# First block of a token-conditioning and expert kernel: loads regrouped on one queue, LoRA tables loaded third, output copy moved to ScalarE's queue

### What is the reference?

```python
# x: (2, 1024, 256) = 2048 tokens of 256; 8 experts of hidden size 512, 2 chosen per token, LoRA rank 16
def cond(x, ...):
    h = _ln(_ln(x, pw_g[path], pw_b[path]), cp_g[c], cp_b[c])      # gathered gains and shifts
    t = _ln(x, tm_g[c], tm_b[c])
    m, n, r = (x + _mlp_ln(state, W1, b1, W2, b2, g, b)[:, None, :] for three small networks)
    s = _ln(x, ms_g[mask], ms_b[mask])
    w = softmax(aw)
    cat = concatenate([w[0]*h, w[1]*t, w[2]*m, w[3]*n, w[4]*r, w[5]*s], -1)
    return _mlp_ln(cat, int_W1, int_b1, int_W2, int_b2, int_g, int_be)
def ffn(xf, ...):
    scores = softmax(xf @ Wg.T); top 2 experts, weights normalized to gates
    h1 = xf W1 + (xf A1) B1 + b1;  h3 = xf W3 + (xf A3) B3 + b3
    g = silu(h1) * h3
    y_e = g W2 + (g A2) B2 + b2
    return sum over the chosen experts of gate * y_e
out = x + ffn(cond(x))
```

### What was edited?

Five parts. (1) The inputs of the small networks are laid out with their second weights last, and loaded in two pieces: 800 columns early, 1536 columns of `W2` (768 KB) after the gather of the path rows and the first piece have landed. (2) The later loads of block 0 all go to SyncE's queue, in a new order: `int_W2`, networks' `W2`, the LoRA tables, x tiles 2 to 5, the rest of `int_W1`, `int_W2T`, the first turned x, the rest of the one-hot ids. (3) VectorE, ScalarE, GpSimd and TensorE do the setup in another order: the centring of `int_W2` and the splitting of the shift table stand before the products of block 0, `networks_layer1` directly behind the first turn of x, the filling matmuls `keep_busy` are gone, and `lora(0)` stands behind `layer2(0)`. (4) The rest of the turned x is loaded behind the writes of `lora_d`, and the first weights of expert 1 directly behind it. (5) The copy of x to the output is issued by ScalarE in block 3 in place of SyncE during expert 1.

```diff
+            sp.dma_start(net[:, 0:NET_W2], a.net[:, 0:NET_W2]).then_inc(S.net_in, 16)
             sp.dma_start(int_w1, ...).then_inc(S.w1_in, 16)
-            sp.dma_start(net, a.net).then_inc(S.net_in, 16)
             sp.wait_ge(S.path_in0, 16 * KB)
+            sp.wait_ge(S.net_in, 16)
+            sp.dma_start(int_w2v[:, :, 0:D], ...).then_inc(S.int_w2_in, 16)
+            sp.dma_start(net[:, NET_W2:], a.net[:, NET_W2:]).then_inc(S.net_in, 16)
+            sp.dma_start(lora_f, a.lora).then_inc(S.lora_in, 16)
+            sp.dma_start(xt_v[:, KB:3 * KB, :], x_v[:, KB:3 * KB, :]).then_inc(S.x_third, 16)
             sp.dma_start(int_w1x, ...).then_inc(S.w1x_in, 16)
-            sp.dma_start(xt_v[:, KB:3 * KB, :], x_v[:, KB:3 * KB, :]).then_inc(S.x_third, 16)
+            sp.dma_start(int_w2T, ...).then_inc(S.w1x_in, 16)
             sp.dma_start(xT[:, 0:2], xT_v[:, 0:2]).then_inc(S.xT_first, 16)
-            sp.dma_start(int_w2v[:, :, 0:D], ...).then_inc(S.int_w2_in, 16)
-            sp.dma_start(int_w2T, ...).then_inc(S.int_w2_in, 16)
+            sp.dma_start(ids_i[0:ROWS, FIRST_IDS:], a.onehot_ids[:, FIRST_IDS:]).then_inc(S.onehot_ids_rest, 16)
...
-            sp.dma_start(xT[:, 2:], xT_v[:, 2:]).then_inc(S.xT_rest, 16)
             for src, parts in ((lora_h, high), (lora_l, low)):
                 for q, columns in parts:
                     sp.dma_start(lora_d[:, q, :, columns], src[:, columns]).then_inc(S.lora_d_out, 16)
+            sp.dma_start(xT[:, 2:], xT_v[:, 2:]).then_inc(S.xT_rest, 16)
+            load_weights(1, (0,))
             sp.wait_ge(S.lora_d_out, 16 * 7)
...
-                load_weights(e, (0,))
+                if e > 1:
+                    load_weights(e, (0,))
...
-                if e == 1:
-                    sp.dma_start(out[0:T, :], a.x).then_inc(S.out_in, 16)
-                    sp.dma_start(out[T:T + PAD, :], a.x[0:PAD, :]).then_inc(S.out_in, 16)
@@ GpSimd
+            pool.wait_ge(S.v, 6)
+            pool.tensor_tensor(v_rs, v_ve, minus_half[:, 0:3 * NBATCH], ALU.pow).then_inc(S.v_rstd, 1)
             lora_low(0)
             lora_low(1)
             lora_low(2)
-            pool.wait_ge(S.v, 6)
-            pool.tensor_tensor(v_rs, v_ve, minus_half[:, 0:3 * NBATCH], ALU.pow).then_inc(S.v_rstd, 1)
+            rstd_h(1)
             lora_low(3)
             gather_path(2)
-            rstd_h(1)
@@ ScalarE
             xhat(0)
-            act.wait_ge(S.path_in0, 16 * KB)
-            act.dma_start(lora_f, a.lora).then_inc(S.lora_in, 16)
-            act.dma_start(ids_i[0:ROWS, FIRST_IDS:], ...).then_inc(S.onehot_ids_rest, 16)
+            copy_xT(0)
             act.wait_ge(S.shift_in, 16)
             ...
-            copy_xT(0)
-            hhat(0)
             act.wait_ge(S.mlp_h_ps, 1)
             ...
+            hhat(0)
             copy_hT(0)
             ...
-            act.wait_ge(S.w1x_in, 16)
-            act.activation(wx, int_w1x[:, 0:DC, :], ACT.Copy, scale=mixw[:, 2:3]).then_inc(S.wx, 1)
             act.wait_ge(S.lora_scaled, 2)
             for half in (slice(0, LORA // 2), slice(LORA // 2, LORA)):
                 act.copy(lora_h[:, half], lora_f[:, half]).then_inc(S.lora_hi, 1)
+            act.wait_ge(S.w1x_in, 32)
+            act.activation(wx, int_w1x[:, 0:DC, :], ACT.Copy, scale=mixw[:, 2:3]).then_inc(S.wx, 1)
...
                 variance(b - 1)
+                if b == 3:
+                    act.dma_start(out[0:T, :], a.x).then_inc(S.out_in, 16)
+                    act.dma_start(out[T:T + PAD, :], a.x[0:PAD, :]).then_inc(S.out_in, 16)
@@ VectorE
             shift_h(0)
+            networks_mix()
+            center_w2()
             keep_shift()
-            networks_mix()
+            split_shift()
+            networks_add()
             products_h(0)
+            split_rest(slice(SHIFT, NTAB), 1, NKIND + 1)
+            networks_center()
             dve.wait_ge(S.x_third, 16)
             stats_x(1, 3)
-            networks_add()
             moments_x(1, 3)
+            networks_variance()
             ...
-            networks_center()
             shift_x(1, 3, 2)
-            center_w2()
-            networks_variance()
+            networks_scale()
             scale_h(1)
-            networks_scale()
-            split_shift()
             stats_h(1)
             moments_h(1)
+            shift_h(1)
             dve.wait_ge(S.x_rest, 16)
             stats_x(3, 5)
-            shift_h(1)
@@ TensorE
             transpose_x(0)
+            networks_layer1()
             ...
             transpose_h(0)
-            networks_layer1()
+            networks_layer2()
             gains_h(0)
             pe.wait_ge(S.shift_f, 1)
-            product_terms(0, 0, networks_layer2)
-            networks_sum(mlp_v, 16, 3)
-            product_terms(0, 1)
-            networks_sum(mlp_sq, 24, 5)
+            product_terms(0, 0, lambda: networks_sum(mlp_v, 16, 3))
+            product_terms(0, 1, lambda: networks_sum(mlp_sq, 24, 5))
...
             gate_weights()
-            keep_busy(ps_hT, 6)
             networks_bias()
...
-            lora(0)
             transpose_h(1)
             layer2(0)
+            lora(0)
             gains_h(1)
             lora(1)
```

More of the change, by code:

```diff
@@ L75 @@
 NET_INT, NET_W1 = NET_B1 + 3 * DC, NET_B1 + 4 * DC
-NET_W2 = NET_W1 + 3 * D
-NET_ROWS = NET_W2 + 3 * DC * D
-NET = NET_ROWS + 3 * 3 * DC
+NET_ROWS = NET_W1 + 3 * D
+NET_W2 = NET_ROWS + 3 * 3 * DC
+NET = NET_W2 + 3 * DC * D
 ds = bass.ds
@@ L191, in build @@
         int_b1 = net[:, NET_INT:NET_W1]
-        mlp_w1 = net[:, NET_W1:NET_W2].rearrange("p (k n) -> p k n", k=3)
+        mlp_w1 = net[:, NET_W1:NET_ROWS].rearrange("p (k n) -> p k n", k=3)
         mlp_b2, mlp_g, mlp_be = (net[:, NET_ROWS + n * 3 * DC:NET_ROWS + (n + 1) * 3 * DC]
                                  for n in range(3))
-        mlp_w2 = net[:, NET_W2:NET_ROWS].rearrange("p (k c n) -> p k c n", k=3, c=DC)
+        mlp_w2 = net[:, NET_W2:NET].rearrange("p (k c n) -> p k c n", k=3, c=DC)
         shift_Z = wl[:, NET:NET + DC * NKIND * ROWS].rearrange("p (c k r) -> p c k r", c=DC, k=NKIND)
@@ L331, in _ @@
             sp.dma_start(xt_v[:, 0:KB, :], x_v[:, 0:KB, :]).then_inc(S.x_first, 16)
+            sp.dma_start(net[:, 0:NET_W2], a.net[:, 0:NET_W2]).then_inc(S.net_in, 16)
             sp.dma_start(int_w1, a.int_W1[:, 0:3 * DC * D].rearrange("p (c n) -> p c n", n=D)).then_inc(S.w1_in, 16)
-            sp.dma_start(net, a.net).then_inc(S.net_in, 16)
             sp.wait_ge(S.path_in0, 16 * KB)
+            sp.wait_ge(S.net_in, 16)
+            sp.dma_start(int_w2v[:, :, 0:D], a.int_W2.rearrange("p (c n) -> p c n", c=DC)).then_inc(S.int_w2_in, 16)
+            sp.dma_start(net[:, NET_W2:], a.net[:, NET_W2:]).then_inc(S.net_in, 16)
+            sp.dma_start(lora_f, a.lora).then_inc(S.lora_in, 16)
+            sp.dma_start(xt_v[:, KB:3 * KB, :], x_v[:, KB:3 * KB, :]).then_inc(S.x_third, 16)
             sp.dma_start(int_w1x, a.int_W1[:, 3 * DC * D:].rearrange("p (c n) -> p c n", n=D)).then_inc(S.w1x_in, 16)
-            sp.dma_start(xt_v[:, KB:3 * KB, :], x_v[:, KB:3 * KB, :]).then_inc(S.x_third, 16)
+            sp.dma_start(int_w2T, a.int_W2T.rearrange("p (c n) -> p c n", c=DC)).then_inc(S.w1x_in, 16)
             sp.dma_start(xT[:, 0:2], xT_v[:, 0:2]).then_inc(S.xT_first, 16)
-            sp.dma_start(int_w2v[:, :, 0:D], a.int_W2.rearrange("p (c n) -> p c n", c=DC)).then_inc(S.int_w2_in, 16)
-            sp.dma_start(int_w2T, a.int_W2T.rearrange("p (c n) -> p c n", c=DC)).then_inc(S.int_w2_in, 16)
+            sp.dma_start(ids_i[0:ROWS, FIRST_IDS:], a.onehot_ids[:, FIRST_IDS:]).then_inc(S.onehot_ids_rest, 16)
             def load_weights(e, parts):
@@ L681, in _ @@
             xhat(0)
-            act.wait_ge(S.path_in0, 16 * KB)
-            act.dma_start(lora_f, a.lora).then_inc(S.lora_in, 16)
-            act.dma_start(ids_i[0:ROWS, FIRST_IDS:], a.onehot_ids[:, FIRST_IDS:]).then_inc(S.onehot_ids_rest, 16)
+            copy_xT(0)
             act.wait_ge(S.shift_in, 16)
@@ L967, in center_w2 @@
             def center_w2():
-                dve.wait_ge(S.int_w2_in, 32)
+                dve.wait_ge(S.int_w2_in, 16)
                 rows = [(int_w2v[:, c, 0:D], P) for c in range(DC)] + [(gain_f[:, B2, :], ROWS)]
@@ L986, in split_shift @@
                 dve.tensor_tensor(gain_r[:, 0:2, :], gain_f[:, SHIFT:, :], gain_tab[:, SHIFT:, :], sub).then_inc(S.tab_r, 1)
-                split_rest(slice(SHIFT, NTAB), 1, NKIND + 1)
             def gate_table():
@@ L1445, in networks_layer2 @@
             def networks_layer2():
+                pe.wait_ge(S.net_in, 32)
                 pe.wait_ge(S.mlp_h, 6)
@@ L1485, in gate_weights @@
             def gate_weights():
-                pe.wait_ge(S.int_w2_in, 32)
+                pe.wait_ge(S.w1x_in, 32)
                 for n in range(DC):
```

### Where does the old version spend its time?

One profiled execution on the slowest core, in us unless ns is written; L12 is line 12 of the kernel. 1 busy time (PEld: TensorE's weight loads), 2 busy tenths in 40 slices (PEclk: granted clock), 3 DMA queues, 4 the chain that ended last, 5 costly groups with the idle time before them and its releaser, 6 DMA issues.

```text
span 346.6 us, 6405 instructions
## 1 busy us (share of the span) xinstructions
PE 315.0 (91%) x1718; PEld 199.2 (57%) x1718; DVE 247.7 (71%) x570; ACT 150.2 (43%) x300; POOL 213.4 (62%) x218
## 2 busy tenths in 40 slices
PE   6599979799999999985999999999999999999950
PEld 3278846466666666652744555665556655565540
DVE  2637948766786877698658987888787767856840
ACT  1365054437657556350034544544444254533440
POOL 3616665958789776665261466887664658648461
PEclk9988859789999999996879999999999999999995
DMA  7999584988466554894157799999999999998952
GB/s 198 332 361 346 185 302 153 387 296 277 149 210 202 175 134 142 346 387 176 48 135 124 132 106 217 158 185 195 167 164 145 154 147 159 209 131 130 155 77 30
DMA packets 80874, 66.92 MB, mean 193 GB/s; under 512 B 64009, under 2 KB 72217, under 8 KB 79897
## 3 DMA queue, kind: packets, MB, share of 16 engines
q1 hardware_dynamic: 71160, 49.32, 56.1%
q0 software_dynamic: 8768, 14.42, 23.5%
q10 hardware_dynamic: 912, 2.77, 2.4%
HBM read 42.35 MB, written 12.12 MB: 157 GB/s over the span
## 4 chain that ended last, share of the span: by engine, by line
PE 35%; DMA 25%; issue 10%; DVE 10%; POOL 8%; POOLq 5%; ACT 5%; DVEq 0%; ACTq 0%
DMA out_rows<-region 21%; PE bank L1403 10%; PE pair L1430 6%; POOLq L582 4%; PE bank L1394 3%; POOL region L576 3%; DMA region<-in_path_tab,region 3%; PE bank L1382 2%; PE bank L1329 2%; POOL out_rows L595 2%; DVE region L1273 1%; PE bank L1358 1%; PE pair L1594 1%; PE bank L1498 1%; DVE region L900 1%
## 5 line engine op out<-in xcount | busy, mean ns | idle before, releaser
L1612 PE MATMUL bank<-w_hi,region 128*128 x312 | 99.8, 382 | 1.1 <-DMA region<-region 1.1
L595 POOL DMA_INDIRECT out_rows<-region x39 | 63.4, 1625 | 46.3 <-ACT region L778 30.8
L1612 PE MATMUL bank<-w_lo,region 128*128 x156 | 59.6, 382 | 0.0
L576 POOL DMA_INDIRECT region<-u_rows,region x39 | 41.2, 1056 | 24.3 <-issue 15.9
L491 POOL TENSOR_TENSOR w_lo<-region,w_hi 128x512 f16<-128x512 f32 x42 | 47.9, 1142 | 12.2 <-ACT w_hi L643 12.0
L1612 PEld LDWEIGHTS bank<-w_hi,region 128*128 128x128 f16 x312 | 30.8, 99 | 35.6 <-issue 3.5
L1403 PE MATMUL bank<-region 128*128 128x256 f32 x192 | 49.6, 396 | 0.0
L643 ACT CAST w_hi<-region 128x512 f16<-128x512 f32 x48 | 29.7, 620 | 32.0 <-DVE region L900 32.0
L768 ACT CAST region<-region 128x512 f16<-128x512 f32 x39 | 24.1, 618 | 38.2 <-DVE region L1273 30.3
L1403 PEld LDWEIGHTS bank<-region 128*128 128x128 f32 x192 | 35.1, 196 | 8.5 <-issue 3.1
L900 DVE SCALAR_TENSOR_TENSOR region<-region,bank 128x512 f32<-128x512 f32 x42 | 28.7, 682 | 12.8 <-PE bank L1387 8.9
(11 more groups left out here) (213 smaller groups left out, 511.7 us busy)
## 6 DMA issues: line engine op xcount, KB each, us to landing
region<-in_W1T SPq DMA_DIRECT2D x8, 512.0 KB, 3.7
region<-in_W3T SPq DMA_DIRECT2D x8, 512.0 KB, 4.5
region<-in_W2T SPq DMA_DIRECT2D x8, 512.0 KB, 4.5
region<-in_biases SPq DMA_DIRECT2D x3, 1280.0 KB, 9.1
u_rows<-region SPq DMA_DIRECT2D x8, 256.0 KB, 4.0
region<-in_int_W SPq DMA_DIRECT2D x2, 768.0 KB, 7.7
region<-in_xT SPq DMA_DIRECT2D x1, 1536.0 KB, 9.9
region<-in_x_tok SPq DMA_DIRECT2D x1, 1280.0 KB, 6.3
```

Of the source, the lines that this page charges most:

```text
L576: pool.indirect_dma_start(rows_in[i % RB], None, u_rows, bass.IndirectOffsetOnAxis(ap=slot_rows[:, 0, i:i + 1], axis=0)).then_inc((S.rows0 ...
L595: pool.indirect_dma_start(out, bass.IndirectOffsetOnAxis(ap=slot_rows[:, 1, i:i + 1], axis=0), gated_rows(i), None, compute_op=ALU.add).th ...
L1612: last = pe.matmul(bank_[:, :], rowsT[q][:, (part_ + c) * P:(part_ + c + 1) * P], w_[:, ds(at + (w + c * H), H)], start=(n == 0), stop=(n ...
```

### How fast was the old version?

| what | value |
|---|---|
| time, 3 runs | median 346.47 us (345.89 to 351.97) |
| the profiled execution | 348.37 us, its span 346.6 us |
| PE busy | 315.0 us, 91% |
| DVE busy | 247.7 us, 71% |
| POOL busy | 213.4 us, 62% |
| ACT busy | 150.2 us, 43% |
| the chain that ended last | PE 35%, DMA 25%, issue 10%, DVE 10%, POOL 8% |
| DMA | 66.92 MB, mean 193 GB/s |

### Did it help?

Slower: a run takes 3.1% more time than it did.

The changed kernel takes 358.12 us (median of 6 runs, 356.79 to 361.71) beside 347.85 us for the kernel before in 6 runs: a ratio of 1.0314, with a 95% interval of 1.0264 to 1.0365. It is slower by about 3%. The profiled execution took 357.39 us, with a span of 355.6 us against 346.6.

What follows compares the result with a forecast made beforehand. Transfers and waits between engines were taken to set the pace before the steady blocks, where TensorE is always busy. From 346.5 us, 2.5 us for loads and 2.5 us for VectorE's setup gave 341.5 us, range 336.5 to 345.8 us.

Steps and rivals of the forecast that it cites:

- a share of 0.60 as room: Steady blocks: the output copy, moved to where the DMA engines are at 0.60, should cost nothing.
- The two terms of the gain: Before the steady blocks: loads about 2.5 us earlier; VectorE's setup, about 5 us moved ahead, counted half, 2.5 us.
- the sum of 5 us: Whole kernel: earlier loads and earlier VectorE setup together take 5 us off 346.5 us.
- a gain at the start is passed on to the end: Steady blocks: TensorE is busy 14.00 of 14 us at full clock, so the start's 5 us reach the end.
- The strongest way to a slower kernel: Block 0: networks' second weights land late, every engine waits, low clock lasts longer; about 349 us, no chance of its own.

### Why was the prediction wrong?

The prediction was a gain of 5 us, 341.5 us; measured were 358.12 us, 3.1% more than before. Places in the kernel are given below by the start of a block's second layer. The changed kernel is 4.7 us ahead at block 0, 2.7 us behind at block 1, 2.6 at block 2, 8.7 at block 3 and 10.5 at block 4.

**The main cause: the output copy, moved into a steady stretch.** The prediction let the copy cost nothing, since it went where the DMA engines were at a share of 0.60. With the copy alone put back to its early place the changed kernel fell from a ratio of 1.0314 to 1.000 (0.9942 to 1.0059); with the late copy as the only edit the kernel before rose to 1.0175 (1.0094 to 1.0256). In the changed kernel TensorE stands 5.8 us, until 104.6 us, waiting for a 144 KB read of the LoRA tables that lands 11.8 us after its issue. The median of the 14 reads of these tables (144 or 72 KB) is 3.3 us. Behind the wait TensorE runs at half clock for a while: the first four matmuls of the second layer take 2.13 us in place of 1.16, and the next block 15.5 us in place of 13.7. Together this is 7.9 us between block 2 and block 4.

**The step that failed was to read a share of 0.60 as room.** In a block of 13.7 us the DMA engines are free for 40%, 5.5 us. The copy moves 3.15 MB. At 196 GB/s for a share of 0.60, a full share would be about 327 GB/s, by which the copy needs 9.6 us; that is an estimate from the figures of the kernel before. So the copy fills more than the free time of one block, and a block asks for a LoRA read twice, at 79.1 and 84.1, then at 92.8 and 97.8 us: the gaps are 5.0 and 8.7 us. The two pieces of the copy took 12.0 us from issue to landing (median). That is longer than either gap, so wherever in the steady part the copy starts, a read is asked for while it is under way; how long TensorE would then wait was measured at one place of the block only. In its early place, in the kernel before, the two reads were asked for at 62.5 and 76.5 us, with 14 us between them, and the copy, issued at 66.1, had nearly all of its time to itself.

**A queue of its own gave no protection.** With the copy at the same moment but on SyncE's queue the read landed after 10.8 us, TensorE waited 4.9 us, and the kernel took 357.0 us. The two queues share the same engines: between 86 and 106 us the copy's queue held 46.3% and the loads' queue 41.0% of them, and the 512 KB of weights ahead of the read took 14.3 us, where such a load takes 5.0 us in the median. They did not share them evenly at any one time: of the packets that began between 90 and 98 us, 52 with 2.36 MB were the copy's and 32 with 0.13 MB the loads'. The Trainium skill, DMA: Bandwidth & Descriptors, section "Queues, rings and completion order", says that each DMA engine takes turns between the queues that have work, a packet at a time. The trace agrees with that only in part: between 94 and 96 us 27 packets of each queue began, with 0.92 MB for the copy and 0.11 MB for the loads, but between 90 and 94 us 19 of the copy's and none of the loads', whose weights had been asked for at 89.3 us. Whether the read would have come in time if it had been asked for ahead of these weights was not tried.

**The second cause: 2 MB put ahead of the first read of the tables.** The prediction took the turned x and the first weights of expert 1, now behind the table writes, as no term at all. The writes reach DRAM at about 60.5 us; the read of expert 1's tables, asked for at once, stands behind these 2 MB on the same queue and takes 7.9 us, and TensorE waits 9.0 us. With this part alone undone, and the copy still late, the read took 4.4 us, the wait was 5.7 us, block 1 came 3.4 us earlier, and the ratio was 1.0176 (1.0091 to 1.0261). With the copy early, undoing this part too took the ratio from 1.000 to 0.9961, which the intervals don't tell apart.

**The two terms of the gain came about as forecast.** The scaled shift table was expected 2.5 us earlier by way of the split network load, and TensorE's matmuls on it start at 15.58 in place of 18.07 us, 2.5 us. The path rows gained less, 0.9 us (14.93 for 15.81). The setup on VectorE was put at half of its 5 us, 2.5 us; block 0's second layer starts 4.7 us earlier in all, at 42.5 us, which leaves 2.2 us for everything but the loads. So the sum of 5 us was right up to that point. The six traces of kernels with this first block put the gain there at 3.6 to 5.8 us, and no run parts its two terms.

**That a gain at the start is passed on to the end was the step that failed for the gain.** With the first block's reordering alone the kernel was 5.8 us ahead at block 0's second layer and only 1.05 us ahead at block 1's, and took 348.17 us, a ratio of 0.9961 (0.9904 to 1.0018), which isn't told from no change. TensorE arrives earlier at tables that go out to DRAM and come back, and the read of them is asked for at 59.5 us, where it was 59.6 before; it waits 4.9 us there. The new order had not moved what this way begins with: the writes to DRAM start at 41.1 us, where they started at 41.35, behind GpSimd's last piece of the split tables (37.35 and 37.61 us). Copying expert 1's tables straight from SBUF left 4.0 us of this wait and the same ratio, but these transfers were still asked for behind the writes, from 53.2 us on. How much of the wait is the late writes, and how much the queue behind them, stays open.

**The strongest way to a slower kernel, as the prediction named it, did not happen.** It was that the small networks' second weights land late and hold up every engine, for about 349 us. They were asked for at 14.6 us, and the matmuls that use them ran from 20.39 us, directly behind the turn of block 0's normalized rows, with no wait for a load. The slower kernel came by another way.

### What carries over to other kernels?

Before moving a bulk transfer into a stretch with free DMA share, work out its megabytes against the free time of the gap between two latency-critical reads, not against the average share; here 3.15 MB needed 12 us and the longest steady gap was 8.7 us. A large transfer asked for just ahead of a small read that the busiest engine awaits delays that read, here to 11.8 us behind the copy and to 7.9 us behind 2 MB of loads; giving the copy a queue of its own didn't help. A gain ahead of a transfer chain that ends at a fixed time is used up there: look for the next wait that doesn't move.

### What did the runs show of the hardware that was not expected?

A stall of TensorE costs more than its idle time. The granted clock in the kernel after, around both of TensorE's long waits (us, then busy us of PE, PEld, DVE, ACT, POOL; granted clock, DMA share, GB/s):

```profile
60.00:64.00 4.00, 0.00 (x0) 0.00 (x0) 2.80 (x10) 1.72 (x3) 3.92 (x4) 0.63 0.99 326
64.00:69.00 5.00, 0.52 (x1) 0.10 (x1) 0.00 (x0) 0.00 (x0) 0.11 (x1) 0.50 0.76 260
...
100.00:105.00 5.00, 0.39 (x1) 0.10 (x1) 0.00 (x0) 0.00 (x0) 1.35 (x2) 0.70 1.00 316
105.00:110.00 5.00, 5.00 (x16) 3.29 (x16) 1.16 (x2) 1.38 (x5) 1.09 (x1) 0.62 0.28 103
```

The clock falls from 1.00 (2.4 GHz) to 0.50 (1.2 GHz) while the engine is idle, and stays low for part of the work behind it: 1.8 us more for the 5.8 us of wait at 99 us.

A shorter wait did it in one trace and not in another. Ahead of block 1's second layer TensorE waits 2.3 us for VectorE in the kernel before and in the same kernel with the copy late. In the first the granted clock is 0.50 from 66 to 70 us, and block 2 follows block 1 after 16.40 us; in the second it is 1.00 over 52 to 71 us, and block 2 follows after 13.68 us. What decided it isn't shown; such a difference of 2.7 us says nothing of the edit.

Spread over chips and runs was larger than the intervals of the first comparison suggest: the kernel before took 345.33 to 353.53 us on one chip. A difference of half a per cent, such as the one of the first block alone, can't be settled with 10 runs here.
